# A decoder layer on eight cores: logits and weights' transposes moved into the cross-attention's products, diagonals to GpSimd, a residual to TensorE

## The chip, the cores and the metric

The kernel runs on the 8 cores of one Trainium2 chip. Every core runs the same program on its own share of the output: cores 0 to 3 compute the four 128-token blocks of the first sequence, cores 4 to 7 those of the second. The metric is the device time of the slowest core, in microseconds (us); the number reported is the median of several runs. The cores exchange nothing.

## The reference

The input is x (2 sequences of 512 tokens, 128 channels), a context of 77 tokens per sequence with a mask, and the layer's weights. All is float32. Cut to what matters:

```python
x = layernorm(x + mamba(x))                     # selective scan, 256 channels, 16 states
x = layernorm(x + cross_attention(x, ctx, mask))  # 16 heads of 8, 77 context tokens
x = layernorm(x + ffn(x))

# in mamba: h = dA_t * h + dBu_t;  y_t = sum_n h * C_t;  out = (y + u*D) * silu(res) @ W_out
# in cross_attention: softmax(q k^T / sqrt(8) - mask) v, head by head
# in ffn, the first of two routed layers:
n1 = layernorm(x)                               # with weight and bias
logits = (n1 / |n1|) @ (sim / |sim|) - sigmoid(gates)
rw = softmax over the 8 experts whose logit is above 0 (the best 2 if none is)
q, k, v = sum_e rw[e] * (n1 @ proj[e])          # then causal attention, o_proj weighted by rw
```

Each core needs keys and values of the whole sequence, so it computes scan, cross-attention and routing for all 512 tokens, and only from the routed queries on its own 128.

## The kernel before

A core holds its sequence as two halves of 256 tokens (HALVES), each of two blocks of 128 (KH). Every engine has its own list of instructions, written out by hand in one function per engine, and runs it in order; semaphores tie the lists together. So the order of the calls in the source is the order of the work, and an instruction that waits holds up all that stands behind it on its engine. PSUM has eight banks; `out_bank`, `V_REP`, `NT`, `XAV` and others say who uses which when.

**The scan.** A loop over 16 units (8 pairs of states for each half). In each, VectorE multiplies (`scan_input`, L1030) and scans (`scan`, L1056), ScalarE makes decays two or three units ahead and copies C (`c_take`), GpSimd multiplies states with C (`products`, L1638), and TensorE adds the products up by the identity (`add_states`). Other work hangs in this loop at fixed units: TensorE makes the replicas of the context's values at unit 11 (`spread_values`, L538 to L545) and projects the first half at unit 10 (`project_out`, L547); VectorE gates that half at unit 10 (`gated`, L1061), adds the residual x to the projection in PSUM and takes the statistics at unit 12 (`mixer_residual`, L1104) and normalizes at unit 14 (`x1_norm`).

**Cross-attention.** Four blocks i = 0 to 3 of 128 tokens. For each: scores on TensorE (`x_scores`), maximum and subtraction on VectorE (`x_max`, `x_subtract`), exponential on ScalarE, transposes on TensorE (`x_transposes`, L649 and L651), a copy on ScalarE (`x_take`), the products with the values (`x_values`, L655: 16 matmuls of the first strips, 8 of the remainders, 16 of the second strips, which also make the softmax's sums), a copy on ScalarE (`out_take`, L1512), transposes back (`x_back`, L699), and division and residual on VectorE (`x_finish`, L1167). The values stand in a block-diagonal form, `v_diag`, which VectorE makes from the replicas in PSUM by two multiplications with a mask (`context_values`, L1113). The second half's queries need that half's x1: `project_out(1)`, `mixer_residual(1)`, `x1_norm(1)`, `x1_transposes(1)`, a copy, `x_query(1)`, a copy.

**Routing.** When a half's two blocks are done: statistics (`x2_stats`), a root on GpSimd, `x2_norm`, transposes (`n_transposes`), a copy, `logits`, then the gates on VectorE (`gate_length`, `gate_ranks`, L1203, `gate_weights`) with a root on GpSimd and an exponential on ScalarE between. The weights in three bf16 parts are transposed (`weights_t`, L731), copied (`weights_take`), spread over the partitions by TensorE (`spread_weights`, L778, two experts at a time, g = 0 to 3 for the first half), multiplied into the normalized tokens by VectorE (`weigh`, L1280), and go into `keys` (L787) and `values` (L797) of the routed attention. `fill` (L403) issues a given number of matmuls that nothing reads. TensorE's list from the first block on is at L740 to L764 and L806 to L823, VectorE's at L1249 to L1293, ScalarE's at L1532 to L1548, GpSimd's at L1689 to L1722.

Of the kernel before, what the change touches and what calls it, by code (L numbers as in the profile page):

```python
# [19 lines left out]
ALU = mybir.AluOpType  # L20
# [85 lines left out]
def decoder_layer(nc, a, out):  # L106
    with ExitStack() as ctx:
# [111 lines left out]
        nrm = sb("nrm", [P, HALVES, KH, C])  # L219
        nT = sb("nT", [P, T])  # L220
# [100 lines left out]
        def spread_bank(g):  # L321
# [16 lines left out]
            "ctxT_psum", "ctxT_ready", "kv_psum", "kv_ready", "vrep_psum", "kdiag_ready", "vdiag_ready", "vone_ready",  # L338
# [53 lines left out]
        def _(pe):  # L392
# [154 lines left out]
            def project_out(hf):  # L547
                pe.wait_ge(ld["wout"], 16)
                pe.wait_ge(s["g_ready"], hf + 1)
                if hf:  # L550

                    pe.wait_ge(s["vdiag_ready"], 1)
                else:

                    pe.wait_ge(s["delta_ready"], HALVES)
                for k in range(KH):
                    for h in range(HV):
                        mm = pe.matmul(ps[:, out_bank(hf), P * k:P * k + P], gT[:, h, P * k:P * k + P], w_out[:, h, :],
                                       start=(h == 0), stop=(h == HV - 1))
                mm.then_inc(s["wout_psum"], 1)  # L560
# [94 lines left out]
            def x_values(i):  # L655
                if i:

                    pe.wait_ge(s["xo_ready"], i)
                else:

                    pe.wait_ge(s["g_ready"], HALVES)
                    pe.wait_ge(s["vdiag_ready"], 1)
                    pe.wait_ge(s["vone_ready"], 1)
                if i == 2:
                    pe.wait_ge(s["x2p_ready"], i)
                    fill("V2", NT)
                if i == K - 1:
                    pe.wait_ge(s["xsub_done"], K)
                    fill("V3", 2)

                def strips_of(m):
                    pe.wait_ge(s["xpT_ready"], 3 * i + 2 + m)
                    for at in range(2):
                        for g in range(GROUPS):
                            rows = slice(ROWS * g, ROWS * (g + 1))
                            ones_ = v_ones[:, m, ROWS * (g % 2):ROWS * (g % 2 + 1)]
                            mm = pe.matmul(ps[rows, XAV, P * at:P * (at + 1)], ones_ if at else v_diag[:, m, rows],  # L677
                                           xpT[i % 2][:, GROUPS * m + g, :], start=(m == 0 and at == 0), stop=True,
                                           skip_group_check=True)
                    return mm  # L680

                strips_of(0)
                for at in range(2):
                    for pair in range(2):
                        rows = slice(2 * ROWS * pair, 2 * ROWS * (pair + 1))
                        pe.matmul(ps[rows, XAV, P * at:P * (at + 1)],
                                  v_ones[0:2 * REST, 2, :] if at else v_diag[0:2 * REST, 2, rows],
                                  xpT[i % 2][0:2 * REST, 8 + pair, :], start=False, stop=True, skip_group_check=True)
                strips_of(1).then_inc(s["xav_psum"], 1)
# [56 lines left out]
            x_values(0)  # L746
            x1_transposes(1)
            x_transposes(1)
            x_query(1)
# [7 lines left out]
            x_values(2)  # L757
            logits(0)
            x_back(2)
            x_transposes(3)  # L760
            x_values(3)
            x_back(3)
            fill("parts0", IDLE)
            weights_t(0)  # L764
# [46 lines left out]
            spread_weights(0)  # L811
            spread_weights(1)
            fill("weigh0", IDLE)
            keys_values(0)
            spread_weights(2)
            n_transposes(1)
            keys(1)
            spread_weights(3)
            logits(1)
            values(1)  # L820
# [99 lines left out]
        def _(dve):  # L920
# [183 lines left out]
            def mixer_residual(hf):  # L1104
                dve.wait_ge(s["wout_psum"], hf + 1)
                got = ps[:, out_bank(hf), 0:TH]
                link(dve.tensor_tensor(got, x[:, hf].rearrange("p k c -> p (k c)"), got, ALU.add))
# [4 lines left out]

            def context_values():  # L1113

                dve.wait_ge(s["vrep_psum"], 1)
                rep = ps[:, V_REP, 0:3 * P].rearrange("p (m a h d) -> p a m h d", m=3, a=2, d=HD)
                for pair in range(2):
                    last = dve.tensor_tensor(v_diag[:].rearrange("p m (a h d) -> p a m h d", a=2, d=HD)[:, pair], rep[:, pair],
                                             pair_of_head.unsqueeze(3).to_broadcast([P, 3, 2 * GH, HD]), ALU.mult)
                last.then_inc(s["vdiag_ready"], 1)  # L1120
# [131 lines left out]
            context_values()  # L1252
# [29 lines left out]

            x_finish(3)
            weigh(0)
# [71 lines left out]
        def _(act):  # L1356
# [101 lines left out]
            for u in range(UNITS):  # L1458
# [9 lines left out]
                if u == UNITS - 1:  # L1468
                    x1T_take(0)
                if u == 3:  # L1470
# [75 lines left out]
            x_take(3)  # L1546
            out_take(3)
            weights_take(0)  # L1548
# [45 lines left out]
        def _(pool):  # L1594
# [21 lines left out]
            def context_keys():  # L1616
# [5 lines left out]
                                   ALU.mult).then_inc(s["kdiag_ready"], 1)  # L1622

# [65 lines left out]
            for u in range(UNITS):  # L1689
# [17 lines left out]
                if u == PAIRS + 3:  # L1707
                    norm_root(rstd[:, 0:KH], KH)
            norm_root(rstd[:, 0:KH], KH)
# [61 lines left out]
```

## Time and profile before

| | us |
|---|---|
| median of 3 runs (174.84 to 175.6) | 175.38 |
| the profiled execution | 176.04 |
| its span on the slowest core (core 2) | 174.3 |
| spans of the eight cores | 170.0 to 174.3 |
| busy on core 2: TensorE, VectorE, ScalarE, GpSimd | 129.5, 121.8, 73.8, 68.2 |

PE is TensorE's matmuls, PEld its weight loads, DVE is VectorE, ACT ScalarE, POOL GpSimd, SP the engine that issues the transfers. The span runs from the first to the last instruction of a core; the profiled execution's time also holds what lies around it. PEclk is the granted TensorE clock as a share of 2.4 GHz, and 0.50 of it is 1.2 GHz. A line such as L731 is a line of the kernel. Transfers fill the first 30 us or so and play no part in what follows.

### The profile page before, as it was taken

Reading aid. Unit: us, or ns where it says so; the run is one execution under the profiler, and the core shown is the slowest. Engines: PE = TensorE matmul, PEld = TensorE weight load, DVE = VectorE, ACT = ScalarE, POOL = GpSimd, SP = SyncE. Lnnn points to the kernel's source line nnn. Section 1 sums busy time; section 2 is a strip of 40 time slices with the busy share of each in tenths; the row PEclk is TensorE's granted clock in tenths of the full one; section 3 lists DMA queues with packets and bytes.
Section 4 is the critical chain, followed back from the end, with each engine's and each line's share of the span. In section 5 each row is a group of like instructions: output and inputs, shape, how many; then the busy total and the mean of one; then the engine's idle time right before and its main releaser. Section 6 shows DMA issues by size and latency. Waiting matters only on the chain.

```text
span 174.3 us, 2327 instructions; the slowest of 8 cores (170.0 to 174.3 us)
## 1 busy us (share of the span) xinstructions
PE 129.5 (74%) x793; PEld 83.9 (48%) x799; DVE 121.8 (70%) x222; ACT 73.8 (42%) x165; POOL 68.2 (39%) x65
## 2 busy tenths in 40 slices
PE   6449992699755776587767777769679979999960
PEld 6348681335222222254322364447357958876640
DVE  0239799939999998999999990995562666025373
ACT  0005889788851965555511245355302022160310
POOL 1027205996929466653865110062051630000331
PEclk9978999569999789999999999999956999999996
DMA  2998970000000000000000000000000000000000
GB/s 48 266 260 230 246 190 5 0 0 2 2 0 0 0 0 0 0 0 4 2 0 0 0 4 0 0 2 4 0 0 6 0 0 0 4 0 0 0 0 17
DMA packets 9518, 5.62 MB, mean 32 GB/s; under 512 B 840, under 2 KB 9173, under 8 KB 9506
## 3 DMA queue, kind: packets, MB, share of 16 engines
q1 hardware_dynamic: 9506, 5.47, 12.2%
q8 instruction: 6, 0.10, 0.2%
q14 instruction: 6, 0.05, 0.1%
HBM read 5.40 MB, written 0.07 MB: 31 GB/s over the span
## 4 chain that ended last, share of the span: by engine, by line
DVE 35%; PE 30%; issue 12%; ACT 10%; POOL 5%; DMA 4%; SPq 1%; DVEq 1%; POOLq 0%; ACTq 0%
DVE states L1056 13%; DVE ps L1030 7%; DMA x<-in_x 4%; PE ps L787 4%; PE ps L797 3%; PE ps L428 3%; ACT decay L1427 3%; PE ps L677 2%; PE ps L778 2%; PE ps L438 2%; PE ps L649 2%; POOL soft L1638 1%; DVE xs_max L1152 1%; PE ps L891 1%; PE ps L523 1%
## 5 line engine op out<-in xcount | busy, mean ns | idle before, releaser
L523 PE MATMUL ps<-prod,const 128*128 128x512 f32 x60 | 32.2, 663 | 3.2 <-POOL prod L1638 3.1
L1638 POOL TENSOR_TENSOR prod<-states,c_rep 128x1024 f32<-128x1024 f32 x10 | 23.7, 2371 | 17.1 <-DVE states L1056 15.4
L1056 DVE TENSOR_TENSOR_SCAN states<-decay,ps 128x1024 f32<-128x1024 f32 x11 | 25.1, 2286 | 4.0 <-ACT carry L1439 2.8
L1649 POOL TENSOR_TENSOR rstd<-var_eps,minus_half 128x2 f32<-128x2 f32 (+1 forms) x6 | 3.9, 654 | 52.3 <-DVE var_eps L1089 52.3
L1030 DVE TENSOR_TENSOR ps<-du,ps 128x1024 f32<-128x1024 f32 x16 | 19.6, 1227 | 1.0
L1427 ACT ACTIVATE decay<-delta,neg_a 128x255 f32<-128x255 f32 x44 | 18.6, 497 | 0.6 <-DVE delta L990 0.6
L523 PEld LDWEIGHTS ps<-prod,const 128*128 128x128 f32 x60 | 11.3, 204 | 14.3 <-issue 9.5
L497 PE MATMUL ps<-bc_parts,sel 96*128 96x256 bf16 x32 | 6.5, 288 | 13.9 <-DVE ps L1030 13.9
L1638 POOL TENSOR_TENSOR prod<-states,late 128x1024 f32<-128x1024 f32 x5 | 11.7, 2349 | 8.6 <-DVE states L1056 8.5
L497 PEld LDWEIGHTS ps<-bc_parts,sel 96*128 96x128 bf16 x32 | 2.6, 100 | 24.8 <-issue 24.4
L1056 DVE TENSOR_TENSOR_SCAN states<-late,ps 128x1024 f32<-128x1024 f32 x5 | 11.4, 2286 | 0.7 <-DVE ps L1038 0.6
L1446 ACT ACTIVATE c_rep<-ps 128x512 f32<-128x512 f32 x11 | 6.5, 593 | 10.4 <-PE ps L508 10.4
L1280 DVE TENSOR_TENSOR prod<-nT,ps 128x512 f32<-128x512 f32 x8 | 5.4, 684 | 6.1 <-PE ps L778 6.1
L787 PE MATMUL ps<-prod,w_k 128*128 128x256 f32 x32 | 9.6, 426 | 0.0
L797 PEld LDWEIGHTS ps<-w_v,prod 128*128 128x128 f32 x64 | 9.1, 210 | 0.4
L797 PE MATMUL ps<-w_v,prod 128*128 128x128 f32 x64 | 9.2, 294 | 0.0
L428 PE MATMUL ps<-xsT,conv_k 128*128 128x256 f32 x32 | 8.8, 431 | 0.0
L1427 ACT ACTIVATE late<-delta,neg_a 128x255 f32<-128x255 f32 x20 | 8.4, 496 | 0.0
L1490 ACT ACTIVATE xp<-xp 128x1232 f32<-128x1232 f32 x4 | 4.9, 1226 | 7.2 <-DVE xp L1163 7.2
L403 PE MATMUL ps<-pick_bf,ident_bf 128*128 128x512 bf16 x25 | 7.3, 389 | 0.6 <-issue 0.5
L1370 ACT ACT_TABLE_LOAD x1 | 1.3, 1283 | 14.8 <-PE ps L428 14.8
L428 PEld LDWEIGHTS ps<-xsT,conv_k 128*128 128x128 f32 x32 | 6.9, 225 | 1.1
(243 smaller groups left out, 264.5 us busy)
## 6 DMA issues: line engine op xcount, KB each, us to landing
w<-in_L_ffn_w SPq DMA_DIRECT2D x2, 512.0 KB, 8.6
conv_k<-in_L_attn_conv_k SPq DMA_DIRECT2D x1, 512.0 KB, 5.5
w_k<-in_L_ffn_k_proj SPq DMA_DIRECT2D x1, 512.0 KB, 6.9
w_v<-in_L_ffn_v_proj SPq DMA_DIRECT2D x1, 512.0 KB, 8.2
w_q<-in_L_ffn_q_proj SPq DMA_DIRECT2D x1, 512.0 KB, 9.1
w_o<-in_L_ffn_o_proj SPq DMA_DIRECT2D x1, 512.0 KB, 8.7
const<-in_consts SPq DMA_DIRECT2D x1, 258.0 KB, 5.9
x<-in_x SPq DMA_DIRECT2D x2, 128.0 KB, 5.0
```

The source lines that it names most:

```text
L403: pe.matmul(bank(at), ident_bf[:], pick_bf[:].rearrange("p k t -> p (k t)"), start=True, stop=True)
L428: mm = pe.matmul(ps[:, conv_bank(hf, g), conv_col(hf, g):conv_col(hf, g) + TH], conv_k[:, t, P * g:P * g + P], xsT[:, g, TH * hf + t:TH * ...
L497: mm = pe.matmul(ps[:, u % 2, TH * i:TH * (i + 1)], sel32[:, 2 * m + i, :], bc_parts[:, hf, :], start=True, stop=True)
L523: mm = pe.matmul(bank(y_bank(hf)), ident, products_of[u][:, HV * i:HV * (i + 1), :], start=(m == 0 and i == 0), stop=(m == PAIRS - 1 and i ...
L787: mk = pe.matmul(ps[:, K_BANKS[hf], 0:TH], w_k[:, e, :], xe[:, g % 4, i, :], start=(e == 0), stop=(e == E - 1), skip_group_check=True)
L797: mv_ = pe.matmul(ps[:, V_BANKS[hf], P * k:P * (k + 1)], xe[:, g % 4, i, P * k:P * k + P], w_v[:, e, :], start=(e == 0 and k == 0), stop=( ...
L1030: dve.tensor_tensor(d_bu.rearrange("p (n h) t -> p n h t", n=2), du[:, hf].unsqueeze(1).to_broadcast([P, 2, HV, TH]), halves_of(u % 2).uns ...
L1056: dve.tensor_tensor_scan(states[:, u % 2].rearrange("p q t -> p (q t)"), decay[u % 3].rearrange("p q t -> p (q t)"), d_bu.rearrange("p q t ...
L1280: dve.tensor_tensor(xe[:, g % 4], nT[:, TH * hf:TH * (hf + 1)].unsqueeze(1).to_broadcast([P, 2, TH]), halves_of(spread_bank(g)), ALU.mult) ...
L1427: act.activation(decay[u % 3][:, q, 1:], delta[:, hf, h, 1:], ACT.Exp, scale=neg_a[:, h, n:n + 1]).then_inc(s["decay_ready"], 1)
L1446: act.activation(c_rep[u % 3].rearrange("p n t -> p (n t)"), bank(C_BANK), ACT.Copy).then_inc(s["crep_ready"], 1)
L1638: pool.tensor_tensor(products_of[u].rearrange("p (n h) t -> p n h t", n=2), states[:, u % 2].rearrange("p (n h) t -> p n h t", n=2), c_rep ...
```

## The change

VectorE's residual add goes to TensorE as two products with the identity ahead of the projection, and its diagonals go to GpSimd, for which ScalarE first copies the replicas to SBUF (into the room of `nrm`, which is used later). And `x_values` gets a place ahead of its last 16 matmuls, in which other work of TensorE can stand. Block 0 has the transposes of the second half's x1 there, block 2 the first half's logits, block 3 the transposes of the first half's weights. With that the orders on TensorE, VectorE and ScalarE change: the second half's query goes ahead of block 1's transposes; the last block's back-transposes and finish go behind the first spread and the first gated product; the spreads, keys and values of the first half interleave anew.

```diff
+        v_rep = nrm[:].rearrange("p a k c -> p (a k c)")[:, 0:3 * P]
...
             def project_out(hf):
                 pe.wait_ge(ld["wout"], 16)
+                if hf:
+                    pe.wait_ge(s["vrep_ready"], 1)
+                else:
+                    pe.wait_ge(s["delta_ready"], HALVES)
+                for k in range(KH):
+                    pe.matmul(ps[:, out_bank(hf), P * k:P * k + P], ident, x[:, hf, k, :], start=(k == 0), stop=False,
+                              skip_group_check=True)
                 pe.wait_ge(s["g_ready"], hf + 1)
-                if hf:
-                    pe.wait_ge(s["vdiag_ready"], 1)
-                else:
-                    pe.wait_ge(s["delta_ready"], HALVES)
                 for k in range(KH):
                     for h in range(HV):
                         mm = pe.matmul(ps[:, out_bank(hf), P * k:P * k + P], gT[:, h, P * k:P * k + P], w_out[:, h, :],
-                                       start=(h == 0), stop=(h == HV - 1))
+                                       start=False, stop=(h == HV - 1), skip_group_check=True)
...
-            def x_values(i):
+            def x_values(i, between=None):
...
+                if between:
+                    between()
                 strips_of(1).then_inc(s["xav_psum"], 1)
...
             x_transposes(0)
-            x_values(0)
-            x1_transposes(1)
+            x_values(0, between=lambda: x1_transposes(1))
+            x_query(1)
             x_transposes(1)
-            x_query(1)
             x_back(0)
...
             n_transposes(0)
-            x_values(2)
-            logits(0)
+            x_values(2, between=lambda: logits(0))
             x_back(2)
             x_transposes(3)
-            x_values(3)
-            x_back(3)
-            fill("parts0", IDLE)
-            weights_t(0)
+            x_values(3, between=lambda: weights_t(0))
...
             spread_weights(0)
+            x_back(3)
+            fill("weigh0", IDLE)
+            keys(0)
             spread_weights(1)
-            fill("weigh0", IDLE)
-            keys_values(0)
+            values(0)
             spread_weights(2)
+            keys(1)
             n_transposes(1)
-            keys(1)
+            values(1)
             spread_weights(3)
             logits(1)
-            values(1)
             keys_values(2)
...
             def mixer_residual(hf):
                 dve.wait_ge(s["wout_psum"], hf + 1)
-                got = ps[:, out_bank(hf), 0:TH]
-                link(dve.tensor_tensor(got, x[:, hf].rearrange("p k c -> p (k c)"), got, ALU.add))
                 norm_stats(mixer_out(hf), mv)
...
             gated(1)
-            context_values()
             x_max(1)
...
+            weigh(0)
             x_finish(3)
-            weigh(0)
             x2_stats(1)
...
                     x1T_take(0)
+                if u == PAIRS + 5:
+                    act.wait_ge(s["vrep_psum"], 1)
+                    act.activation(v_rep, ps[:, V_REP, 0:3 * P], ACT.Copy).then_inc(s["vrep_ready"], 1)
...
             x_take(3)
+            weights_take(0)
             out_take(3)
-            weights_take(0)
...
+            def context_values():
+                pool.wait_ge(s["vrep_ready"], 1)
+                rep = v_rep.rearrange("p (m a h d) -> p a m h d", m=3, a=2, d=HD)
+                for pair in range(2):
+                    last = pool.tensor_tensor(v_diag[:].rearrange("p m (a h d) -> p a m h d", a=2, d=HD)[:, pair], rep[:, pair],
+                                              pair_of_head.unsqueeze(3).to_broadcast([P, 3, 2 * GH, HD]), ALU.mult)
+                last.then_inc(s["vdiag_ready"], 1)
...
                     norm_root(rstd[:, 0:KH], KH)
+                if u == PAIRS + 6:
+                    context_values()
```

## Rows read from the trace of the kernel before

**Rows 1.** Spans and mean granted clock of the cores.
```profile
core 2: 174.3 us, clock 0.933
core 3: 173.6 us, clock 0.939
```

**Rows 2.** Busy time by stage, core 2: PE, PEld, DVE, ACT, POOL, PEclk, DMA, GB/s.
```profile
75.00:98.60 23.60, 17.18 (x72) 7.90 (x72) 22.07 (x25) 7.49 (x19) 12.43 (x6) 1.00 0.00 1
```

**Rows 3.** Instructions in order of time, core 2: start, us, engine, line, operation.
```profile
126.47 0.69 DVE L1280 TENSOR_TENSOR prod<-nT,ps 128x512 f32<-128x512 f32 x1 [0.23 <-PE ps L778]
...
140.65 0.28 PE L731 MATMUL ps<-ident_bf,rw_parts 128*24 128x128 bf16 x2 [0.36 <-DVE rw_parts L1244]
```

**Rows 4.** The same two events in the timeline of core 3.
```profile
127.26 0.69 DVE L1280 TENSOR_TENSOR prod<-nT,ps 128x512 f32<-128x512 f32 x1 [0.23 <-PE ps L778]
...
139.98 0.28 PE L731 MATMUL ps<-ident_bf,rw_parts 128*24 128x128 bf16 x2 [0.19 <-DVE rw_parts L1244]
```

**Rows 5.** The same two events in the timeline of core 6.
```profile
125.35 0.69 DVE L1280 TENSOR_TENSOR prod<-nT,ps 128x512 f32<-128x512 f32 x1 [0.23 <-PE ps L778]
...
136.42 0.28 PE L731 MATMUL ps<-ident_bf,rw_parts 128*24 128x128 bf16 x2 [0.19 <-DVE rw_parts L1244]
```

**Rows 6.** Busy time in four microseconds of the keys and values, core 2.
```profile
128.20:132.20 4.00, 3.98 (x13) 3.31 (x13) 1.10 (x3) 0.00 (x0) 2.94 (x4) 0.50 0.00 0
```

**Rows 7.** The same four microseconds on core 6.
```profile
128.20:132.20 4.00, 4.00 (x29) 3.08 (x29) 1.74 (x4) 0.98 (x2) 2.02 (x4) 1.00 0.02 6
```

**Rows 8.** Timeline of core 2 in the scan's second half.
```profile
78.56 1.00 PE L542 MATMUL ps<-v_sb,xp 77*128 77x64 f32 x8
...
80.36 0.41 DVE L1107 TENSOR_TENSOR ps<-x,ps 128x256 f32<-128x256 f32 x1
...
80.80 0.50 DVE L1077 BATCH_NORM_STATS2 stats<-ps 128x6 f32<-128x128 f32 x2
...
94.17 2.35 POOL L1638 TENSOR_TENSOR soft<-states,c_rep 128x1024 f32<-128x1024 f32 x1 [2.10 <-DVE states L1056]
```

**Rows 9.** Timeline of core 2 in the first block.
```profile
99.20 0.61 DVE L1118 TENSOR_TENSOR v_diag<-ps,const 128x192 f32<-128x192 f32 x2
...
99.96 1.13 PE L558 MATMUL ps<-w_out,gT 128*128 128x128 f32 x8 [0.54 <-DVE v_diag L1118]
...
103.83 0.72 DVE L1095 TENSOR_SCALAR x<-ps,mv,rstd 128x128 f32<-128x128 f32 x2
...
105.72 0.38 ACT L1512 ACTIVATE xo<-ps 128x256 f32<-128x256 f32 x1
```

**Rows 10.** Groups of instructions of GpSimd by line and shape.
```profile
L1619 POOL TENSOR_TENSOR k_diag<-kT,const 128x1232 f32<-128x1232 f32 x1 | 2.3, 2265 | 0.0
```

**Rows 11.** Chain of waits in the first blocks, core 2: start, us, what.
```profile
104.46 0.57 PE ps L677 x16
...
106.20 1.06 PE ps L649 x8
...
107.48 0.45 PE ps L571 x2
...
108.39 0.45 PE ps L699 x2
...
109.78 1.41 DVE xs_max L1152
```

**Rows 12.** Timeline of core 2 in the third and fourth block.
```profile
118.67 0.61 PE L719 MATMUL ps<-simn,nT 128*128 128x8 f32 x4
...
119.59 0.41 PE L699 MATMUL ps<-const,xo 128*128 128x128 f32 x2
...
120.86 0.35 DVE L1203 SCALAR_TENSOR_TENSOR g_l<-ps,g_rn,gates 128x8 f32<-128x8 f32 x2
...
123.69 0.17 DVE L1244 TENSOR_TENSOR rw_parts<-g_r,rw_parts 128x16 bf16<-128x16 f32 x1
...
125.22 0.28 PE L731 MATMUL ps<-ident_bf,rw_parts 128*24 128x128 bf16 x2
```

More of the change, by code:

```diff
@@ L337, in decoder_layer @@
             "wout_psum", "dve_chain", "var_ready", "rstd_ready", "resid_ready", "x1_ready", "x1T_psum", "x1T_ready", "q_psum", "qT_ready",
-            "ctxT_psum", "ctxT_ready", "kv_psum", "kv_ready", "vrep_psum", "kdiag_ready", "vdiag_ready", "vone_ready",
+            "ctxT_psum", "ctxT_ready", "kv_psum", "kv_ready", "vrep_psum", "vrep_ready", "kdiag_ready", "vdiag_ready", "vone_ready",
             "masks_ready", "masksmall_ready", "xs_psum", "xmax_ready", "xsub_done", "xexp_done", "xpT_psum", "xpT_ready",
@@ L548, in project_out @@
                 pe.wait_ge(ld["wout"], 16)
-                pe.wait_ge(s["g_ready"], hf + 1)
                 if hf:
-                    pe.wait_ge(s["vdiag_ready"], 1)
+                    pe.wait_ge(s["vrep_ready"], 1)
                 else:
@@ L556, in project_out @@
                 for k in range(KH):
+                    pe.matmul(ps[:, out_bank(hf), P * k:P * k + P], ident, x[:, hf, k, :], start=(k == 0), stop=False,
+                              skip_group_check=True)
+                pe.wait_ge(s["g_ready"], hf + 1)
+                for k in range(KH):
                     for h in range(HV):
                         mm = pe.matmul(ps[:, out_bank(hf), P * k:P * k + P], gT[:, h, P * k:P * k + P], w_out[:, h, :],
-                                       start=(h == 0), stop=(h == HV - 1))
+                                       start=False, stop=(h == HV - 1), skip_group_check=True)
                 mm.then_inc(s["wout_psum"], 1)
@@ L1111, in x1_norm @@
                 norm_apply(blocks_of(x1, hf), mixer_out(hf), mv, rstd, "x1_ready")
[L1113 to L1120, printed above, removed]
             def router_gates():
```

## The prediction

> **What bounds the kernel now.** I first read the cores' spans: core 2 is the slowest at 174.3 us, core 3 next at 173.6 [rows 1]. The profiled execution took 176.04 us, so 1.74 us lie around core 2's span; it stands 0.66 us above the median of 175.38 us. Then the busy time by stage. In the second half of the scan VectorE is busy 22.07 of 23.60 us, ScalarE 7.49 [rows 2]: what leaves VectorE there leaves the span. After the scan four query blocks run through a chain that changes engine every half microsecond, so there it matters only which wait ends last, and I read the chain of waits.
>
> Last I compared cores between two events: the first gated product of the first half's tokens (L1280) and the transposes of the second half's weights (L731). Core 2 needs 14.18 us from the one to the other (126.47 to 140.65) [rows 3], core 3 12.72 (127.26 to 139.98) [rows 4], core 6 only 11.07 (125.35 to 136.42) [rows 5]. The reason is in the granted clock: in the same four microseconds core 2 has 0.50, which is 1.2 GHz, and gets through 13 matmuls [rows 6]; core 6 has 1.00 (2.4 GHz) and gets through 29 [rows 7]. So the low clock costs core 2 3.11 us and core 3 1.65 us. It comes where TensorE does one short thing at a time: a transpose, a wait for a copy, a spread, a wait for VectorE.
>
> **The change, part by part.** All times are core 2's old ones, so each part gives how far its own stage moves.
>
> *Residual by TensorE.* VectorE loses one add per half. In the first half that add and its link take 80.36 to 80.80, between two scans: **-0.44 us** [rows 8]. TensorE gets two products with the identity per half. The projection's four products show as eight instructions in 1.13 us [rows 9], so two are at most 0.57 and, if all hidden, nothing. In the first half they stand ahead of the wait for the gated output, where TensorE waits for VectorE anyway. In the second half they fill the 0.54 us that the projection now waits for the diagonals [rows 9]; I take the projection to end 0.1 earlier (between 0 and 0.54).
>
> *Diagonals by GpSimd.* VectorE loses 0.61 us for the pair [rows 9]. GpSimd's price for this form isn't in the trace. Its nearest row, the keys' diagonals, is 2.27 us for 1232 columns [rows 10]; by columns 192 are 0.35, the whole row bounds one from above. I take 0.6 each, since short instructions cost more per column. Two are 1.2; they stand between the last two products, where GpSimd is idle 2.10 us [rows 8], so I cost them at nothing. At the upper bound (4.5) the last product would come 2.4 late. *GPSIMD Engine Reference* of the Trainium skill (section 4.1, engine selection) speaks against this move: elementwise work with two inputs belongs on VectorE, GpSimd being about twice slower. By that rule the pair would take 1.2 (an estimate) for VectorE's 0.61 and the sum would be 0.6 us worse; the idle stretch in the row is why I don't add it.
>
> GpSimd takes the replicas from SBUF, so ScalarE first copies 384 columns, some 0.57 us by its 0.38 for 256 [rows 9], behind a new wait for them. They end at 79.56 [rows 8]. Behind that wait stand a C copy and the next decays; their readers are the product and the scan after the next scan, which can't start before the statistics that begin at 80.80 [rows 8]. ScalarE works a third of this stage [rows 2]: nothing.
>
> *First block.* Without 0.43 and 0.61 ahead of it, of which perhaps 0.3 of the second is lost to waiting for the scores, VectorE has the second half's x1 ready 0.6 to 0.7 before 104.55 [rows 9]. Now x1's transposes stand inside the first block's values, after which the second 16 products run. In the chain those begin at 104.46 and take 0.57 [rows 11]. New: start at 104.36, transposes 0.22, products 0.57, so the sums are ready near 105.2, copied by 105.65 (0.38 [rows 9] and its start). The query runs during that copy. The next block's transposes start at 105.75 and take 1.28 (106.20 to 107.48) [rows 11]. Before, the query, its copy and only then the back-transposes (108.39) followed [rows 11]; now the query is long copied, and they start at 107.03. The maximum of block three follows at its old distance (1.39): **-1.35 us**. If x1 is no earlier it is -0.9; if the projection gains its whole wait, -1.8.
>
> *Third and fourth block.* The first half's logits move ahead of the last 16 products of block three. Their matmuls start 0.57 earlier than 118.67 but block three's sums come later: its back-transposes move from 119.59 to about 120.2, +0.6 [rows 12]. VectorE's queue holds the finish of block three ahead of the gates, so the gates move from 120.86 to 121.46 and the weights' parts are ready 3.0 later [rows 12], at 124.46. Before, the parts lay ready at 123.86 until TensorE took them at 125.22, behind the fourth block's back-transposes [rows 12]; now TensorE takes them at once, between the fourth block's products. Transposes to weighing take 1.25 as before (125.22 to 126.47) [rows 12, 3], so weighing starts at 125.76: **-0.71 us**. Bounds: -1.3 if VectorE keeps its old time for the gates, +0.2 if TensorE meets the parts late.
>
> *Behind the first spread.* The fourth block's finish is three short instructions of VectorE, some 0.9 us: between 125.22 and 126.47 it waits for its input, runs them and idles 0.23 [rows 12, 3]. It now stands behind the first gated product and ahead of the second half's statistics. Part of that is swallowed, since the normalized block that comes of them had to wait for TensorE's keys and values; I take **+0.6 us**, an estimate between 0 and +0.9. Keys ahead of the second spread and values after it use the same matmuls as before.
>
> These four give -0.44 - 1.35 - 0.71 + 0.6 = **-1.9 us** on every core.
>
> *The clock.* The stretch that now runs one short thing at a time becomes tight: weights' transposes between products, spread, back-transposes, two fill matmuls, keys, none with a wait above some 0.4 us by the times above. I expect the clock to stay at 2.4 GHz there on most cores: -3.11 on core 2, -1.65 on core 3. Bounds: nothing, and all of it. What is late next is then core 3: 173.6 - 1.9 - 1.65 = 170.05 us, against core 2's 174.3 - 1.9 - 3.11 = 169.3. With 1.74 around it that is **171.8 us**, 3.6 below the median. The start of the program spreads the cores anew in each execution, so I don't carry the 0.66 over.
>
> **The rivals.** *The low clock stays* in the same place. For it: cores 2 and 3 both had it [rows 3, 4], and the stretch still has short matmuls and copies to wait for. Then the keys, now ahead of the second spread, delay it at the slow rate, and the last two parts give +0.5 in place of -0.1: 175.38 - 0.44 - 1.35 + 0.5 = 174.1 us. *The gain is given back*: the clock stays low and x1 is no earlier, so its transposes hold the block's last products back; -0.44 - 0.9 + 0.5 gives 174.5, and with parts met late as well about 175. Against it: the add and the diagonals do leave VectorE's queue. *Slower, by a low clock one block earlier*: the splits add waits around blocks three and four; if the clock falls there and is still low in the keys, the old cost stays (-1.3 in all) and a second one as large as core 2's 3.1 comes on top: 177.2 us. It decides from 2.2 us of extra matmul time on the chain (1.3 + 0.9). Against it: the added waits are half a microsecond each, and there are none of several in a row.
>
> **How the numbers follow.** Clock recovered 0.60 (170.3 to 173.0); low clock stays 0.20 (173.4 to 174.4); given back 0.11; slower 0.09. The likeliest gives 171.8. The range of 8 in 10 holds the first two: 170.3, where the first block's bound of -1.8 and one lucky core meet, to 174.4. A measurement of this kernel tells about 0.5% (0.9 us) from no change, so faster means under 174.5: 0.60 + 0.20 = 0.80; within 0.11; slower 0.09.
>
> **What would show it.** In the changed kernel: statistics after unit 12's scan start right behind it; GpSimd's two diagonals lie in its idle stretch and the last product doesn't move against its scan; the query's copy is over before block two's transposes end, and block three's maximum starts about 8.5 us after the second half's projection (now 109.78 - 99.96 = 9.82) [rows 9, 11]; the gates start 0.6 later against block three, the weighing 0.7 earlier. From the first gated product to the second weights' transposes it should be about 11.7 us on every core, at a granted clock of 1.00. The forecast is wrong if that stretch still has 0.50 on the slowest core, or if the transposes of x1 wait for VectorE.

## The result, and the profile after

The changed kernel takes 173.59 us (median of 6 runs, 172.72 to 173.97) against 175.68 us before (6 runs, 174.84 to 175.88): a ratio of 0.9881, 95% interval [0.9851, 0.9911], so faster by 1.2%. The profiled execution after is 172.72, the lowest of its six, with a span of 170.9 on core 3; the one before, 176.04, lies above all six of its runs. So the two profiles differ by 3.3 us, the medians by 2.1. In some executions of these kernels the cores of one die run some per cent longer at a lower clock, so ratios below are of executions without that, and in the one profile that has it (the third experiment, cores 6 and 7: spans of 181 us, mean clock 0.80) those two cores are not read.

I cut every core's span at five starts: the gating of the first half (the zero of the table), the gating of the second half (G), the maximum of block three (M), the first gated product (W) and the transposes of the second half's weights (T). All but the last two stages are the same on all cores within 0.03 us.

| us | first gating to G | G to M | M to W | W to T, core by core | T to the end |
|---|---|---|---|---|---|
| before | 26.66 | 11.15 | 16.73 | 13.98, 12.61, 14.18, 12.72, 14.18, 12.84, 11.07, 12.85 | 33.6 |
| after | 26.19 | 9.64 | 16.05 | 11.86 to 12.03 on all eight | 35.02 to 35.13 on seven, 33.45 on core 5 |
| difference | -0.47 | -1.51 | -0.68 | -0.6 to -2.3; +0.8 to +1.0 against core 6 of before | +1.4 to +1.5; -0.15 on core 5 |

On the slowest cores, 2 before and 3 after, the first gating starts at 71.93 and 71.95, so the spans differ by -0.47 - 1.51 - 0.69 - 2.16 + 1.41 = -3.42 us.

First the cores' spans after (two of the eight), then the row of the page with the clock that TensorE was granted in 40 slices of 4.27 us:

```profile
core 3: 170.9 us, clock 0.924
...
core 5: 167.6 us, clock 0.961
```

```profile
PEclk9957998589978987999999999999999969999997
```

From the middle of the scan on (slice 17, 68.4 us) one digit stands out beside the last: the 6 of the stretch from 136.7 to 141.0 us. Core 5, the only core without that fall, is 3.3 us shorter than core 3, of which 1.6 is that stage and 1.55 its earlier start.

Now the timeline of the changed kernel on core 3 (start, duration, engine, line, operation, tiles, count, idle time before and what ended it), with line numbers of the changed kernel:

```profile
79.61 0.49 ACT L1463 ACTIVATE nrm<-ps 128x384 f32<-128x384 f32 x1 [2.90 <-PE ps L543]
...
80.38 0.47 DVE L1080 BATCH_NORM_STATS2 stats<-ps 128x6 f32<-128x128 f32 x2
...
91.58 1.00 POOL L1623 TENSOR_TENSOR v_diag<-nrm,const 128x192 f32<-128x192 f32 x2
...
93.72 2.34 POOL L1641 TENSOR_TENSOR soft<-states,c_rep 128x1024 f32<-128x1024 f32 x1 [1.14 <-DVE states L1059]
...
99.44 1.06 PE L562 MATMUL ps<-w_out,gT 128*128 128x128 f32 x8
...
103.80 0.44 PE L569 MATMUL ps<-const,x 128*128 128x128 f32 x2
...
105.48 0.38 ACT L1445 ACTIVATE qT<-ps 128x256 f32<-128x256 f32 x1 [0.21 <-PE ps L575]
...
106.49 0.38 PE L705 MATMUL ps<-const,xo 128*128 128x128 f32 x2
...
107.78 1.44 DVE L1144 TENSOR_REDUCE xs_max<-ps 128x16 f32<-128x1232 f32 x1
...
116.02 0.61 PE L725 MATMUL ps<-simn,nT 128*128 128x8 f32 x4
...
118.24 0.41 PE L705 MATMUL ps<-const,xo 128*128 128x128 f32 x2 [0.59 <-ACT xo L1506]
...
119.52 0.35 DVE L1195 SCALAR_TENSOR_TENSOR g_l<-ps,g_rn,gates 128x8 f32<-128x8 f32 x2
...
123.82 0.69 DVE L1271 TENSOR_TENSOR prod<-nT,ps 128x512 f32<-128x512 f32 x1 [1.30 <-PE ps L779]
...
135.84 0.28 PE L737 MATMUL ps<-ident_bf,rw_parts 128*24 128x128 bf16 x2 [1.24 <-DVE rw_parts L1236]
...
136.59 0.61 PE L779 MATMUL ps<-rwT,sel 24*128 24x256 bf16 x4 [0.47 <-ACT rwT L1523]
...
137.90 1.58 PE L788 MATMUL ps<-prod,w_k 128*128 128x256 f32 x4
...
139.28 1.91 PE L798 MATMUL ps<-w_v,prod 128*128 128x128 f32 x8
```

The reader is to see four things. In the scan the statistics (80.38) come where the add stood, and GpSimd's diagonals (1.00 us for two) lie in its wait for the scan, 1.14 of which is still left [rows 8]. In the first block the query's copy (105.48 to 105.86) is over 0.63 us before the back-transposes start (106.49), and the maximum of block three starts 8.34 after the projection, before 9.82 [rows 9, 11]. The first gated product comes 4.30 after the gates, before 5.61 [rows 3, 12]. And behind the second weights' transposes, for which TensorE waited 1.24 us, four keys take 1.58 and eight values 1.91 us.

Busy time by stretch (stretch and its length, then PE, PEld, DVE, ACT, POOL busy, granted clock, DMA share, GB/s) for core 3 after: the first half's keys, the wait, and the second half's keys and values:

```profile
124.50:128.50 4.00, 3.96 (x23) 2.79 (x22) 3.52 (x14) 0.00 (x0) 1.92 (x3) 1.00 0.00 0
128.50:132.50 4.00, 4.00 (x32) 3.56 (x31) 1.22 (x5) 1.00 (x3) 2.26 (x4) 1.00 0.02 4
...
134.60:136.60 2.00, 0.29 (x4) 0.12 (x3) 1.09 (x5) 0.44 (x2) 1.52 (x3) 1.00 0.00 0
138.30:141.10 2.80, 2.80 (x11) 2.31 (x10) 1.25 (x5) 0.00 (x0) 0.00 (x0) 0.50 0.00 0
```

In the first half's keys, where core 2 had 1.2 GHz before [rows 6], the clock is now 2.4 GHz. In the second half's it is 1.2 GHz, with TensorE busy the whole time.

### The profile page after: what moved, and what is told of

The parts are those of the page before. It is cut to its first block, busy times and chain, and to the rows that moved or that the text cites. A ratio compares the mean times of both kernels' runs of the same rounds, so it can differ in the third digit from the quotient of the medians.

```text
span 170.9 us, 2348 instructions; the slowest of 8 cores (167.6 to 170.9 us)
## 1 busy us (share of the span) xinstructions
PE 132.4 (77%) x807; PEld 85.7 (50%) x807; DVE 120.2 (70%) x218; ACT 74.5 (44%) x166; POOL 68.2 (40%) x67
## 4 chain that ended last, share of the span: by engine, by line
DVE 36%; PE 31%; issue 11%; ACT 9%; POOL 6%; DMA 4%; SPq 1%; DVEq 1%; POOLq 0%; ACTq 0%
DVE states L1059 13%; DVE ps L1033 7%; DMA x<-in_x 4%; PE ps L788 4%; PE ps L798 4%; PE ps L429 3%; ACT decay L1418 3%; PE ps L439 2%; PE ps L681 2%; PE ps L779 2%; POOL prod L1641 2%; POOL soft L1641 1%; DVE xs_max L1144 1%; PE ps L894 1%; PE ps L524 1%
## 5 line engine op out<-in xcount | busy, mean ns | idle before, releaser
L524 PE MATMUL ps<-prod,const 128*128 128x512 f32 x60 | 32.8, 674 | 2.9 <-POOL prod L1641 2.8
L498 PE MATMUL ps<-bc_parts,sel 96*128 96x256 bf16 x32 | 6.5, 287 | 12.0 <-DVE ps L1033 12.0
L429 PE MATMUL ps<-xsT,conv_k 128*128 128x256 f32 x32 | 9.9, 472 | 0.0
L429 PEld LDWEIGHTS ps<-xsT,conv_k 128*128 128x128 f32 x32 | 7.7, 249 | 1.4
L404 PE MATMUL ps<-pick_bf,ident_bf 128*128 128x512 bf16 x30 | 8.3, 379 | 0.0
L509 PE MATMUL ps<-bc_parts,sel 96*128 96x256 bf16 x32 | 6.7, 294 | 1.1 <-ACT late L1437 1.1
```

The costliest lines, as they stand in the source:

```text
L404: pe.matmul(bank(at), ident_bf[:], pick_bf[:].rearrange("p k t -> p (k t)"), start=True, stop=True)
L429: mm = pe.matmul(ps[:, conv_bank(hf, g), conv_col(hf, g):conv_col(hf, g) + TH], conv_k[:, t, P * g:P * g + P], xsT[:, g, TH * hf + t:TH * ...
L498: mm = pe.matmul(ps[:, u % 2, TH * i:TH * (i + 1)], sel32[:, 2 * m + i, :], bc_parts[:, hf, :], start=True, stop=True)
L509: mm = pe.matmul(ps[:, C_BANK, TH * i:TH * (i + 1)], sel32[:, NS + 2 * m + i, :], bc_parts[:, hf, :], start=True, stop=True)
L524: mm = pe.matmul(bank(y_bank(hf)), ident, products_of[u][:, HV * i:HV * (i + 1), :], start=(m == 0 and i == 0), stop=(m == PAIRS - 1 and i ...
```

## The experiments

Filler matmuls (`fill`) give results that nobody reads; every kernel below computes the whole output.

**1. Is the growth behind the second transposes the clock?** The changed kernel with 5 fillers ahead of those transposes and 2 behind them (`FILL` gets "parts1": 5 and "spread1": 2; label e1_fill_second).

```diff
             keys_values(3)
+            fill("parts1", IDLE)
             weights_t(1)
+            fill("spread1", IDLE)
```

> Theory A (TensorE's waiting ahead of the second half's weights lets the clock fall in that half's keys, and this takes back part of the gain): with 5 matmuls in the wait and 2 behind the transposes the granted clock stays at 1.00 there, the stretch from the second weights' transposes to the end goes from 35.1 us back to the 33.6 of the kernel before, and the time is 1.4 us under the changed kernel's: about 172.2 us, ratio to the kernel before 0.980. Rival B (the clock falls there whatever TensorE does just before): the stretch stays at 35.1, ratio 0.988, or a little worse for the added matmuls.

Measured: ratio 0.9806 [0.9771, 0.9842], 171.77 us in the profiled execution. T to the end is 33.42 to 33.50 on all eight cores; the other stages are those of the changed kernel, except M to W on core 4 (17.07, with a granted clock of 0.59 between 116 and 120 us). Timeline and stretch of core 3:

```profile
133.22 1.24 PE L404 MATMUL ps<-pick_bf,ident_bf 128*128 128x512 bf16 x5
...
134.46 0.28 PE L737 MATMUL ps<-ident_bf,rw_parts 128*24 128x128 bf16 x2
...
134.68 0.60 PE L404 MATMUL ps<-pick_bf,ident_bf 128*128 128x512 bf16 x2
...
136.52 1.03 PE L788 MATMUL ps<-prod,w_k 128*128 128x256 f32 x4
...
137.38 1.05 PE L798 MATMUL ps<-w_v,prod 128*128 128x128 f32 x8
```

```profile
137.50:141.50 4.00, 4.00 (x34) 3.31 (x32) 2.50 (x6) 1.09 (x2) 0.00 (x0) 1.00 0.00 0
```

The same four keys take 1.03 in place of 1.58, the eight values 1.05 in place of 1.91: 1.4 us there, and 1.6 to the end. The fillers run where TensorE waited, and the transposes come as soon as their weights. So the growth is the clock, and seven matmuls that nobody reads remove it.

**2. Do the new orders of the fourth block matter for the clock?** The changed kernel with the old orders of all three engines from the fourth block's values on (e2_undo_tail).

```diff
-            x_values(3, between=lambda: weights_t(0))
+            x_values(3)
+            x_back(3)
+            fill("parts0", IDLE)
+            weights_t(0)
...
             spread_weights(0)
-            x_back(3)
-            fill("weigh0", IDLE)
-            keys(0)
             spread_weights(1)
-            values(0)
+            fill("weigh0", IDLE)
+            keys_values(0)
             spread_weights(2)
-            keys(1)
             n_transposes(1)
-            values(1)
+            keys(1)
             spread_weights(3)
             logits(1)
+            values(1)
...
-            weigh(0)
             x_finish(3)
+            weigh(0)
...
-            weights_take(0)
             out_take(3)
+            weights_take(0)
```

> Everything from the fourth block's products on in the old order, the rest as changed. Theory A: the low clock is back in the first half's keys on most cores, 12.6 to 14.2 us from the first gated product to the second weights' transposes instead of 11.9, and the stretch behind it is at 33.6 again; first block and residual keep their -1.8, so the time is 174.0 to 174.6, ratio 0.990 to 0.994. Rival B (the new order of the tail gains nothing): ratio 0.988 as the changed kernel.

Measured: ratio 0.987 [0.9802, 0.9939], 173.33 us in the profiled execution. M to W is 17.35 (+1.30), W to T 11.06 (-0.81), T to the end 33.41 to 33.53. The low clock came on four of the eight cores, in two places: in the first keys on cores 5 and 6 (W to T 12.67), and a block earlier on cores 3 and 4 (M to W 19.7, 2.35 more). Two cores' stretches, core 3 first:

```profile
112.00:118.00 6.00, 4.51 (x57) 3.12 (x55) 3.07 (x5) 3.85 (x7) 3.54 (x5) 0.82 0.01 4
118.00:124.00 6.00, 5.89 (x48) 4.02 (x52) 3.53 (x21) 1.58 (x4) 0.00 (x0) 0.61 0.00 0
```

```profile
118.00:124.00 6.00, 4.25 (x58) 2.54 (x56) 3.98 (x24) 2.33 (x6) 0.00 (x0) 1.00 0.00 0
```

With the same program core 0 passes 118 to 124 at 2.4 GHz, core 3 at 0.61 of it on average. The ratio is the one that the rival gave, and its interval holds both forecasts, so the time does not choose between them. The stages say more. Against theory A, the low clock in the first keys is on two cores, not on most. In line with theory A, the fall behind T is gone on all eight cores (-1.6), also on the six whose first keys ran at 2.4 GHz, and TensorE waits 0.18 to 0.35 us ahead of T in place of 1.08 to 1.25. So the fall behind T comes with the new orders of the tail. The slowest cores are those with the new place of the low clock. At full clock the reordered tail is worth 1.30 - 0.81 = 0.49 us.

**3. What do the two moves between engines give alone?** Residual on TensorE and diagonals on GpSimd, every order as before: the edit above and the two below (e3_engines_only).

```diff
-            x_values(0, between=lambda: x1_transposes(1))
-            x_query(1)
+            x_values(0)
+            x1_transposes(1)
             x_transposes(1)
+            x_query(1)
...
-            x_values(2, between=lambda: logits(0))
+            x_values(2)
+            logits(0)
```

> Only the residual by TensorE and the diagonals by GpSimd; all orders as before. Theory A: -0.44 from the scan, and of the first block only what the shorter way to x1 gives, 0 to 0.5: -0.4 to -0.9 us, ratio 0.995 to 0.998; the low clock stays. Rival B (the engines' part is most of the gain): ratio 0.990 or less.

Measured: ratio 0.9914 [0.9886, 0.9941]. On cores 0 to 5 the stages against before are 26.19 (-0.47), 11.02 (-0.13), 16.62 (-0.11) and 33.45 (-0.15): -0.86 in all. W to T is 11.05 on two of the six and 12.6 on four. Core 1:

```profile
97.85 0.69 DVE L1073 TENSOR_TENSOR gT<-zT,ps 128x512 f32<-128x512 f32 x1 [0.21 <-PE ps L524]
...
107.51 0.44 PE L705 MATMUL ps<-const,xo 128*128 128x128 f32 x2 [0.47 <-ACT qT L1448]
...
108.86 1.44 DVE L1147 TENSOR_REDUCE xs_max<-ps 128x16 f32<-128x1232 f32 x1
```

The back-transposes still wait for the query's copy (0.47), so 0.61 us less work on VectorE gives 0.13. The stages give what the moves were expected to give alone at most, 0.5%, yet the ratio, 1.5 us, lies between the two forecasts: below theory A's 0.995, above the rival's 0.990. The likely rest is W to T, which averages 12.1 us on the six cores against 13.05 on the eight before, and 14 us on none of them against three before; no run separates it. By the ratios the two moves alone give 1.5 of the whole change's 2.1 us, most of the gain, as the rival had it. The new orders do win 1.37 and 0.49 us at full clock (experiments 6 and 2), but the logits' place costs 0.72 (experiment 5) and the low clock behind T 1.6.

**4. Is the low clock of before a matter of what TensorE does there?** The kernel before with five fillers ("copy0": 2, "spread0": 3), no order changed (e4_before_filled).

```diff
             weights_t(0)
+            fill("copy0", IDLE)
...
             spread_weights(0)
+            fill("spread0", IDLE)
             spread_weights(1)
```

> The kernel before with 2 matmuls that nothing reads behind the first half's weights' transposes and 3 behind the first spread, no other change. Theory A: the clock stays at 1.00 in the first half's keys, 11.1 to 11.6 us from the first gated product to the second weights' transposes on every core; the slowest core gains 1.5 to 3, less 1.4 if the second half's keys then run at the low clock: -0.5 to -2.5 us, ratio 0.986 to 0.997. Rival B (the clock does not hang on what TensorE does there): ratio 1.000 or above.

Measured: ratio 0.9914 [0.9882, 0.9946]. W to T is 11.05 to 11.22 on all eight cores, all other stages are those of before. Core 2, the one with 14.18 before:

```profile
124.97 0.60 PE L403 MATMUL ps<-pick_bf,ident_bf 128*128 128x512 bf16 x2
...
125.89 0.82 PE L403 MATMUL ps<-pick_bf,ident_bf 128*128 128x512 bf16 x3
...
127.58 1.03 PE L788 MATMUL ps<-prod,w_k 128*128 128x256 f32 x4
...
137.06 0.28 PE L731 MATMUL ps<-ident_bf,rw_parts 128*24 128x128 bf16 x2 [0.20 <-DVE rw_parts L1246]
```

Five fillers recover all that the change recovered in this stage, and 0.8 us more, since they cost the stage nothing. The change of order isn't needed for the clock. And though the first half's keys run at 2.4 GHz here on every core, nothing falls behind T: 33.56 to 33.64 us to the end, with a wait of 0.19 to 0.35 ahead of T (0.20 in the row above).

**5. What do the logits inside block three bring?** Experiment 1 with them behind it again (e5_logits_after).

```diff
-            x_values(2, between=lambda: logits(0))
+            x_values(2)
+            logits(0)
```

> The changed kernel with the 5 and 2 filling matmuls of before, and the first half's logits behind block three's products as in the old kernel. Theory A (the logits ahead of the last products delay block three's sums by 0.6 and with them everything behind, and win nothing since the gates wait for block three's finish in VectorE's list): from block three's maximum to the first gated product 15.4 us instead of 16.05, the other stretches unchanged, time 0.6 us under the filled kernel's 172.0: 171.4. Rival B (the earlier logits do bring the gates forward): 16.6, as with the engines' part alone; time 172.6.

Measured: ratio 0.9739 [0.9699, 0.9779], 171.26 us. M to W is 15.31 to 15.34 on all eight cores, 0.72 less. Core 0:

```profile
108.69 1.44 DVE L1147 TENSOR_REDUCE xs_max<-ps 128x16 f32<-128x1232 f32 x1
...
117.51 0.61 PE L725 MATMUL ps<-simn,nT 128*128 128x8 f32 x4
...
118.43 0.41 PE L705 MATMUL ps<-const,xo 128*128 128x128 f32 x2
...
119.71 0.35 DVE L1198 SCALAR_TENSOR_TENSOR g_l<-ps,g_rn,gates 128x8 f32<-128x8 f32 x2
...
124.02 0.69 DVE L1274 TENSOR_TENSOR prod<-nT,ps 128x512 f32<-128x512 f32 x1 [1.30 <-PE ps L780]
```

From the maximum of block three the logits come at 8.82 here, at 8.24 in the changed kernel (116.02 - 107.78). But the back-transposes come at 9.74 in place of 10.46, and the gates follow them at the same distance (1.28), because VectorE's queue has block three's finish ahead of the gates. So this part of the change costs 0.72 us and brings nothing.

**6. Is the first block's gain the place of x1's transposes and the query?** Experiment 1 with that block's old order (e6_first_undone); one run.

```diff
-            x_values(0, between=lambda: x1_transposes(1))
-            x_query(1)
+            x_values(0)
+            x1_transposes(1)
             x_transposes(1)
+            x_query(1)
```

> The changed kernel with the filling matmuls, but the transposes of x1 behind the first block's values and the query behind block two's transposes, as in the old kernel. Theory A: from the gated output to block three's maximum 11.0 us, as with the engines' part alone, instead of 9.64, so these two moves are worth 1.4 us of the 1.5 in this stretch and the shorter way to x1 0.13. Rival B (the engines' part makes x1 ready sooner and that is most of it): 10.2 or less.

Measured: 174.09 us. G to M is 11.01 on all eight cores, the other stages are those of experiment 1. Core 0:

```profile
97.76 0.69 DVE L1073 TENSOR_TENSOR gT<-zT,ps 128x512 f32<-128x512 f32 x1 [0.21 <-PE ps L524]
...
107.43 0.44 PE L705 MATMUL ps<-const,xo 128*128 128x128 f32 x2 [0.47 <-ACT qT L1448]
...
108.77 1.44 DVE L1147 TENSOR_REDUCE xs_max<-ps 128x16 f32<-128x1232 f32 x1
```

The wait of 0.47 for the query's copy is back. So of 1.51 us the order gives 1.37 on top of the engines' 0.13. No run has the new order without the engines' part. The rows allow an estimate: x1 is ready 5.35 us after G in the changed kernel (core 3) and 5.96 before (104.55 [rows 9] - 98.59), and its transposes start 5.66 after G (103.80 - 98.14), so with x1 at its old time they would start about 0.3 later, and about 0.3 of the 1.37 needs the engines' part too.

**7. What are the extra 0.8 us between W and T?** The changed kernel with the second half's transposes ahead of the second keys, its logits ahead of the second values, and three fillers at T ("parts1": 1, "spread1": 2; e7_early_norm).

```diff
             spread_weights(2)
-            keys(1)
             n_transposes(1)
-            values(1)
+            keys(1)
             spread_weights(3)
             logits(1)
+            values(1)
             keys_values(2)
             keys_values(3)
+            fill("parts1", IDLE)
             weights_t(1)
+            fill("spread1", IDLE)
```

> The changed kernel with the second half's transposes ahead of the second keys and its logits ahead of the second values, as the old kernel had them, and 1 and 2 filling matmuls. Theory A (the 0.8 to 0.95 that the stretch from the first gated product to the second weights' transposes is longer than core 6's 11.07 comes from TensorE's order, the normalized block waiting for the keys): 11.2 to 11.3 us instead of 11.87. Rival B (it comes from the finish of the fourth block behind the first gated product, on VectorE): 11.8. Behind it 33.5 in both; time 171.4 or 172.0.

Measured: ratio 0.9801 [0.9762, 0.984], 172.46 us. W to T is 11.42 on four cores, 11.59 on two and 13.03 on cores 0 and 1, where the clock fell; core 5 lost 1.0 in M to W (clock 0.67 between 116 and 120 us). Core 6 of the changed kernel, then of this one:

```profile
122.70 0.69 DVE L1271 TENSOR_TENSOR prod<-nT,ps 128x512 f32<-128x512 f32 x1 [1.30 <-PE ps L779]
...
127.29 0.38 PE L717 MATMUL ps<-const,nrm 128*128 128x128 f32 x2
...
134.58 0.28 PE L737 MATMUL ps<-ident_bf,rw_parts 128*24 128x128 bf16 x2 [1.09 <-DVE rw_parts L1236]
```

```profile
123.04 0.69 DVE L1273 TENSOR_TENSOR prod<-nT,ps 128x512 f32<-128x512 f32 x1 [1.30 <-PE ps L779]
...
127.18 0.41 PE L717 MATMUL ps<-const,nrm 128*128 128x128 f32 x2 [0.45 <-DVE nrm L1100]
...
134.47 0.28 PE L737 MATMUL ps<-ident_bf,rw_parts 128*24 128x128 bf16 x2
```

The transposes of the normalized block come 4.14 after W in place of 4.59, and T 11.43 in place of 11.88: both 0.45 earlier, between what the two theories gave. So about half of the 0.8 was TensorE's order, in which the keys stood ahead of the transposes. The transposes now wait for VectorE itself (0.45). The other half goes with block four's finish ahead of the statistics on VectorE: on core 6 they start 0.61 us after W before and 1.54 after W in the changed kernel, with the finish's three instructions between; no run undoes that alone. The time is no better than experiment 1's, since two cores lost 1.6 us to the clock in W to T, the slowest among them.

**8. Experiments 5 and 7 together** (e8_both): logits behind block three, the order and the three fillers of 7.

```diff
-            x_values(2, between=lambda: logits(0))
+            x_values(2)
+            logits(0)
...
             spread_weights(2)
-            keys(1)
             n_transposes(1)
-            values(1)
+            keys(1)
             spread_weights(3)
             logits(1)
+            values(1)
             keys_values(2)
             keys_values(3)
+            fill("parts1", IDLE)
             weights_t(1)
+            fill("spread1", IDLE)
```

> The two last edits together: logits behind block three's products, second half's transposes ahead of the second keys, 1 and 2 filling matmuls. By theory A of both runs: 15.4 and 11.3 us in the two stretches, 33.5 behind them, clock at 1.00 throughout: 170.8 us, ratio 0.973. If either rival holds, 171.4 or more; if the clock falls in the shorter gaps, 172 to 173.

Measured: ratio 0.9728 [0.97, 0.9757], 170.99 us in the profiled execution, spans 167.4 to 169.2. M to W is 15.32, W to T 11.41 to 11.59, T to the end 33.43 to 33.50 on all eight cores. Slowest core, the end of the first half's keys and values and the start of the second half's:

```profile
131.00:135.00 4.00, 4.00 (x30) 3.79 (x30) 2.88 (x17) 0.22 (x1) 3.32 (x6) 1.00 0.00 0
135.00:139.00 4.00, 4.00 (x28) 2.46 (x28) 2.63 (x8) 1.17 (x4) 1.25 (x3) 1.00 0.00 0
```

No core shows the low clock in the keys. This version is faster than both kernels, 1.5% below the changed one by the two ratios.

## Why the prediction was right in sign and 1.8 us too low

- **Residual: held.** -0.44 forecast, -0.47 measured.
- **Diagonals by GpSimd: held.** 1.2 us estimated for the pair, 1.00 measured, hidden in the idle stretch. For the two engines' elementwise work the Trainium skill (*GPSIMD Engine Reference*, section 4.1, engine selection) gives about a factor of two when there are two inputs; here it is 1.00 against VectorE's 0.61 [rows 9], 1.6, and it costs nothing as long as GpSimd waits for the scan.
- **First block: held.** -1.35 forecast, -1.51 measured, and by experiments 3 and 6 for the reason given: 1.37 from the order, about 0.3 of it only because x1 is ready earlier (an estimate, experiment 6).
- **Third and fourth block: held.** -0.71 forecast, -0.68 measured; it is a loss of 0.72 by the logits (0.6 forecast), a gain of 1.30 by the new orders around block four (experiment 2), which the forecast put down to the weights' transposes, and 0.11 that came with the engines' part (experiment 3) and that nothing here explains.
- **Behind the first spread: right mechanism, too small.** +0.6 forecast, +0.8 to +1.0 measured. The working counted VectorE's three instructions and left out that on TensorE the keys now stand ahead of the normalized block's transposes, about 0.45 of it (experiment 7).
- **The clock in the first half's keys: held.** 2.4 GHz on all eight cores. Experiment 4 adds that fillers alone do this.
- **The step that failed is the end of the sum: "What is late next is then core 3".** The prediction carried the old time of everything behind the second weights' transposes over as it stood, 33.6 us, and looked for a new low clock only one block earlier. It came one half later, behind T: 35.05 in place of 33.45, 1.6 us on seven of eight cores. What the prediction passed over is the order: "Keys ahead of the second spread and values after it use the same matmuls as before". They do, but the second values now stand ahead of the second half's logits instead of behind them. Core 6 of the kernel before, then of the changed one (values by `w_v`, logits by `simn`):

```profile
130.66 0.61 PE L719 MATMUL ps<-simn,nT 128*128 128x8 f32 x4
...
131.57 1.14 PE L797 MATMUL ps<-w_v,prod 128*128 128x128 f32 x8
```

```profile
127.50 1.06 PE L798 MATMUL ps<-w_v,prod 128*128 128x128 f32 x8
...
128.81 0.61 PE L725 MATMUL ps<-simn,nT 128*128 128x8 f32 x4
```

From these logits to T, where VectorE makes the second half's gates, it takes 5.76 us before [rows 5] and 5.77 after (134.58). TensorE has about 1 us less to do in that time, so it waits 1.09 us ahead of T in place of 0.19; on the eight cores 1.08 to 1.25 in place of 0.19 to 0.36. Behind the wait it does two transposes, waits again, and the clock falls. That the first half's keys run at full rate is not the reason: with the tail's old orders they do so on 17 cores (core 6 before, six in experiment 2, two in experiment 3, eight in experiment 4), the wait ahead of T is 0.18 to 0.35 there, and none of them falls behind T (33.4 to 33.6). Experiment 2 shows that the new orders of the tail bring the fall, experiment 1 that fillers in and behind the wait remove it; that among these orders it is the place of the values is read from the rows, no run moves them alone. With the fall removed, experiment 1 lands at 171.77 in its profiled execution, by a ratio of 0.9806 at 172.2, near the forecast of 171.8.

The rival "the low clock stays" had the nearest time (174.1) by another mechanism: the clock left its old place and fell in another. The measured 173.59 lies in that rival's stretch (173.4 to 174.4) and outside that of the forecast's own case (170.3 to 173.0), so that the range of 8 in 10 holds it is luck as far as the mechanism goes. The rival "one block earlier" did not happen in the changed kernel's profile, but it exists: at 1.0 us on one core each in experiments 1 and 7, which share its third and fourth block, at 2.35 on two cores in experiment 2. It is absent where the logits stand behind block three (5 and 8), but also in experiment 6, which has the logits inside; one profile each does not show what decides it. On the slowest core, of 2.16 us regained between W and T, 1.41 are given back behind T.

## What to carry to other kernels

When a new order moves work of TensorE ahead of a product that another engine waits for, TensorE has less left to do while that engine works, and its next wait grows: price that wait, and price it as a place for the low clock. The terms behind the edit are not unchanged because no line of them changed. A few matmuls that nobody reads, put into waits that exist anyway, cured the clock here at no cost to the stage, and they separate the clock's share from the order's in one run. And work moved forward on one engine brings nothing if its reader's queue has something later ahead of it: look at the reader's queue first.

## What the runs showed of the hardware

In the changed kernel the clock fell behind short waits: on core 3 the longest one of TensorE between 123 us and the fall was 1.24 us, followed by two transposes, a wait of 0.47 and short matmuls. On that core the fall came when the engine was busy again without a pause, so 1.2 GHz was paid in busy time (138.3 to 141.1, busy 2.80 of 2.80 us at 0.50). Where the clock fell differed from core to core in one execution, though the instructions were the same and the stages ahead of it as long within 0.2 us: in the one profile of each, seven of eight cores after (core 5 had the same waits, 1.08 and 0.47, and did not fall), seven of eight before, four of eight in two places in experiment 2. One fall cost 1.0 to 3.1 us. The Trainium skill (*TensorE: Matmul & The Clock Gate*, Part 1) says that the array's clock is halved or not by how busy it has been recently; the runs agree in direction, since five and seven fillers kept it at 2.4 GHz in the stages where they stand in experiments 4 and 1.
